# Two load buffers, ownership masks in two parts, and a new order of all five engines in a conditioned attention and expert layer

## The chip, the cores and the metric

The kernel runs on one core of a Trainium2 chip. Its five engines each work through their own list of instructions in order: TensorE (PE), VectorE (DVE), ScalarE (ACT), GpSimd (POOL) and SyncE (SP, which here only issues DMAs). They meet at semaphores alone. The metric is the device time of one execution in microseconds; lower is better.

## The reference

For each of 8 batches of 128 tokens of 512 values the layer computes, in float32:

```python
c = einsum(x, cond_weight[itok_B_3_7])                 # a 512x512 weight chosen for each batch
q, k, v = rope(c @ Wq), rope(c @ Wk), c @ Wv           # 32 query heads, 8 key groups, head size 16
ctx = softmax(q k / 4, causal) @ v
x1 = x + ctx @ Wo
y = x1 @ W.T + (x1 @ lora_A[labeler]) @ lora_B.T * 0.5 # labeler = itok_B_0_2, rank 32
base = y @ W_base.T + b_base
w = softmax(top2(y @ W_router.T))                      # 8 experts, 2 chosen for each token
out = x1 + base + sum_e w_e * (y @ A_e.T) @ B_e.T * 2  # rank 16
```

## The kernel before

Every float32 matrix product is made of three products of parts: each operand is split in a high part (rounded to the fast format, by a copy on ACT) and a low part (value minus high part, on DVE or POOL), and hi x hi, hi x lo and lo x hi are summed. So ahead of nearly each product on PE stand an ACT copy and a DVE or POOL subtraction.

**Start.** `first_loads` on SP asks for the ids, the LoRA factor, the four k-parts of the FFN weights, the turned input of batch 0 (`xt_raw`), the four parts of its condition weights (`cond_raw`), then w2 and the qkv weights. POOL makes the tables first (`tables()`: the identity matrix `ident`, the causal mask `later`, constants) and adds to the semaphore `tables_made` as each is ready. PE begins with `warm_up(16)`, sixteen products of `ident` with itself that wait for `tables_made`. Then come ten "fusions" (`fuse(0)` to `fuse(9)`), which multiply the second condition's weights into the FFN weights, spread between the first batches' own work.

**Batches.** Each batch f passes through `condition(f)` (c = x W, 12 products), `transpose_c`, `project_q`/`project_kv` (high and low), the rotation (DVE and POOL), `transpose_qk`, `scores_late`/`scores_early` with a maximum taken blockwise by DVE (`maxima_*`, `double_*`, `spread_maxima`) and subtracted on PE (`less_maxima`), the exponentials on ACT, `context`, `project_out`, `transpose_x1`, the FFN (`ffn_high`, `ffn_low_half`, `ffn_rank`), the choice of experts on DVE and `finish_*`. The stages of three batches are interleaved: while batch f is conditioned, f-1 is in its scores and f-3 in its FFN. The order is written out by hand, one list of calls for each engine.

**Loads in the steady state.** There is one `cond_raw` (1 MB) and one `xt_raw` (256 KB). `load_condition(g)` on SP waits until the low parts of batch g-1's weights and input have been made by POOL (`cond_lo`, `xt_lo`), and then issues both. ACT's `split_xt(g)` and `split_condition(g, ks)` wait for them and for `c_done`, and stand in ACT's list among the copies that PE needs sooner, such as `split_c`, which makes the high part of the turned c.

**Masks.** `owns()` on DVE derives from `ident` which rows belong to which head and block (eleven small instructions up to `after`). `mask` on PE, `split_k` on ACT and DVE, and the maxima need its results. It stands between `rotate_k(0)` and `split_q(0)`; `condition(1)` on PE waits for `split_q(0)` (`q_lo`), since both use the bank `y_ps`.

Lines in the rows that follow: L360 to L379 `tables`, L383 POOL `split_xt`, L388 `split_condition`, L520 any ACT copy, L831 any DVE low part, L836 to L861 `owns`, L902 late maxima, L952 `spread_maxima`, L1029 DVE `split_q`, L1347, L1348 and L1352 high and low products of a projection, L1358 transposes, L1372 and L1383 scores, L1418 `less_maxima`, L1458 to L1460 `condition`, L1625 to L1627 `fuse`, L1634 `warm_up`.

Of the kernel before, what the change touches and what calls it, by code (L numbers as in the profile page):

```python
# [5 lines left out]
ALU = mybir.AluOpType  # L6
# [9 lines left out]
P = 128  # L16
# [3 lines left out]
def build_program(nc, x, x_t, cond_ids, lora_ids, cond_w_t, w_qkv, w_o, cos, sin, w2, lora_a, lora_b, ffn_t, base_bias,  # L20
# [9 lines left out]
    BATCH, T, D = x.shape  # L30
# [27 lines left out]
    with ExitStack() as ctx:  # L58
# [25 lines left out]
        cond_raw = sb("cond_raw", [P, KT, D])  # L84
# [33 lines left out]


# [17 lines left out]
        xt_raw = sb("xt_raw", [P, KT, P])  # L137
# [45 lines left out]
        cond_in, xt_in, x_in, a_in = sem("cond_in"), sem("xt_in"), sem("x_in"), sem("a_in")  # L183
# [78 lines left out]
        def _(sp):  # L262
            def load_condition(g):
                n = sp.value_load(ids[0:1, g:g + 1], min_val=0, max_val=NCOND - 1)
                if g == 1:
                    sp.wait_ge(cond_lo_first, KT)
                else:
                    sp.wait_ge(cond_lo, KT * (g - 1))
                sp.wait_ge(xt_lo, g)
                sp.dma_start(cond_raw[:, :, :],  # L270
                             cond_w_t[bass.ds(n, 1), :, :].rearrange("a (k p) o -> p (a k) o", p=P)
                             ).then_inc(cond_in, 16)
                sp.dma_start(xt_raw[:, :, :], x_t[g:g + 1, :, :].rearrange("a (k p) s -> p (a k) s", p=P)
                             ).then_inc(xt_in, 16)
# [20 lines left out]
            def first_loads():  # L295
# [3 lines left out]
                for k in range(KT):  # L299
                    sp.dma_start(stage_ffn[:, k, :], ffn_t[k * P:(k + 1) * P, :]).then_inc(ffn_in[k], 16)  # L300
                sp.dma_start(xt_raw[:, :, :], x_t[0:1, :, :].rearrange("a (k p) s -> p (a k) s", p=P)
                             ).then_inc(xt_in, 16)
                sp.wait_ge(ids_in, 32)
                n = sp.value_load(ids[0:1, 0:1], min_val=0, max_val=NCOND - 1)
                for k in range(KT):
                    sp.dma_start(cond_raw[:, k:k + 1, :], cond_w_t[bass.ds(n, 1), k * P:(k + 1) * P, :]
# [29 lines left out]
            store(0)  # L336
            load_x(3)
            load_condition(6)
            store(1)
            load_x(4)  # L340
            load_a(4)
            load_condition(7)
            store(2)
            store(3)
            load_a(5)
            load_x(5)
            load_a(6)
# [10 lines left out]
        def _(pool):  # L358
# [22 lines left out]
            def split_xt(g):  # L381
                pool.wait_ge(xt_hi, g + 1)
                pool.tensor_tensor(xt.lo[:, :, :], xt_raw[:, :, :], f32(xt.hi[:, :, :]), ALU.subtract  # L383
                                   ).then_inc(xt_lo, 1)

            def split_condition(g, k):
                pool.wait_ge(cond_hi, KT * g + k + 1)
                pool.tensor_tensor(cond_w.lo[:, k, :], cond_raw[:, k, :], f32(cond_w.hi[:, k, :]), ALU.subtract  # L388
# [42 lines left out]

            tables()
            split_xt(0)
            split_condition(1, 0)
            split_xt(1)
            add_rotated(0, rope_q, 0, D)
            add_rotated(0, rope_k, D, KV)
            split_condition(1, 1)
            split_condition(1, 2)
            split_condition(1, 3)  # L440
            split_condition(2, 0)
            split_condition(2, 1)
            add_rotated(1, rope_q, 0, D)
            add_rotated(1, rope_k, D, KV)
            split_xt(2)
            split_condition(2, 2)
            split_condition(2, 3)
            split_output(0)
            split_output(1)
            split_output(2)  # L450
            split_output(3)
            split_condition(3, 0)
            split_experts()
            split_condition(3, 1)
            split_xt(3)
            add_rotated(2, rope_q, 0, D)
            split_a(0)
            add_rotated(2, rope_k, D, KV)
            split_condition(3, 2)
            split_condition(3, 3)  # L460
            add_bias(0)
            split_condition(4, 0)
            split_condition(4, 1)
            split_xt(4)
            add_rotated(3, rope_q, 0, D)
            add_x_base(0)
            add_rotated(3, rope_k, D, KV)
            split_condition(4, 2)
            split_a(1)
            split_condition(4, 3)  # L470
            split_a(2)
            split_condition(5, 0)
            add_out(0)
            split_condition(5, 1)
            add_bias(1)
            add_rotated(4, rope_q, 0, D)
            add_rotated(4, rope_k, D, KV)
            add_x_base(1)
            split_condition(5, 2)
            split_xt(5)  # L480
# [1442 lines left out]
```

## Time and profile before

| | |
|---|---|
| runs | 229.81, 230.97, 232.29 us; median 230.97 |
| the profiled execution | 230.24 us, span 228.5 us |
| PE busy | 208.4 us, 91% |
| DVE busy | 170.5 us, 75% |
| ACT busy | 111.6 us, 49% |
| POOL busy | 93.8 us, 41% |
| DMA | 21.11 MB, mean 92 GB/s |
| mean granted TensorE clock | 0.983 |

The span goes from the first instruction to the last; the device time has 1.7 us more around it. All durations below are from this one execution. "Idle before" in a row is the time that the engine stood ahead of that instruction, with the releaser that ended it.

### The profile page before, as it was taken

What the parts mean: (1) busy time and instruction counts of PE and PEld (TensorE: products, weight loads), DVE (VectorE), ACT (ScalarE), POOL (GpSimd) and SP (SyncE); (2) the same over time, 40 slices, a digit from 0 to 9 for tenths busy, and PEclk for the clock granted to TensorE, in tenths of its full rate; (3) what the DMA queues carried; (4) which work ended last, traced back from release to release, by engine and by line L of the source; (5) the groups of instructions that cost most, each with busy time, mean ns of one, the idle gap of its engine ahead of it and who ended that gap; (6) DMA issues with size and microseconds to landing.
All of it is one profiled execution on the core that took longest, in us unless ns stands there. A gap on an engine that the chain in (4) does not pass through costs nothing.

```text
span 228.5 us, 4740 instructions
## 1 busy us (share of the span) xinstructions
PE 208.4 (91%) x1687; PEld 163.2 (71%) x1687; DVE 170.5 (75%) x476; ACT 111.6 (49%) x255; POOL 93.8 (41%) x106
## 2 busy tenths in 40 slices
PE   6899949999899999999999599999999989699994
PEld 6778948786578777768787387867877766367784
DVE  1799492964988697968786587598769799867863
ACT  4697542667483457542743375529552641403210
POOL 6200670476986039408480639275820342001120
PEclk9999999999999999999999999999999999769999
DMA  5999707005102700361027002611200030003011
GB/s 134 345 402 353 265 0 232 3 0 180 52 0 59 230 2 6 80 222 46 1 57 262 8 1 57 214 65 46 60 11 3 1 92 14 1 0 95 0 47 46
DMA packets 18411, 21.11 MB, mean 92 GB/s; under 512 B 5844, under 2 KB 9940, under 8 KB 18388
## 3 DMA queue, kind: packets, MB, share of 16 engines
q1 hardware_dynamic: 18388, 20.81, 28.7%
q8 instruction: 13, 0.21, 0.4%
q14 instruction: 10, 0.08, 0.1%
HBM read 18.71 MB, written 2.10 MB: 91 GB/s over the span
## 4 chain that ended last, share of the span: by engine, by line
PE 63%; DVE 14%; ACT 7%; DMA 6%; issue 4%; SPq 3%; POOL 2%; DVEq 0%; POOLq 0%; ACTq 0%
PE bank L1347 12%; PE bank L1348 10%; PE bank L1352 9%; DMA xt_raw<-x_t 4%; PE bank L1442 3%; PE bank L1458 3%; DVE max_both L902 3%; PE bank L1372 3%; PE bank L1383 3%; PE bank L1358 3%; PE bank L1418 3%; DMA stage_b<-w 3%; ACT late L520 3%; PE bank L1460 2%; PE bank L1459 2%
## 5 line engine op out<-in xcount | busy, mean ns | idle before, releaser
L388 POOL TENSOR_TENSOR cond_w_lo<-cond_raw,cond_w_hi 128x512 fp32r<-128x512 f32 x28 | 35.9, 1290 | 44.5 <-ACT cond_w_hi L520 44.4
L407 POOL TENSOR_TENSOR rope_b<-rope_a,rope_b 128x512 f32<-128x512 f32 (+1 forms) x16 | 15.0, 946 | 30.6 <-DVE rope_b L997 30.6
L1347 PE MATMUL bank<-qkv_w_hi,c_t_hi 128*128 128x512 f32 (+1 forms) x64 | 21.3, 349 | 3.1 <-DVE c_t_lo L831 3.1
L902 DVE TRANSPOSE_TENSOR_REDUCE max_both<-bank 128x16 f32<-128x512 f32 x32 | 20.1, 684 | 5.1 <-PE bank L1392 5.1
L1347 PE MATMUL bank<-fused_w_hi,late 128*128 128x324 f32 (+2 forms) x68 | 21.1, 324 | 2.0 <-ACT late L520 2.0
L520 ACT ACTIVATE cond_w_hi<-cond_raw 128x512 fp32r<-128x512 f32 x32 | 19.6, 628 | 3.6 <-DMA cond_raw<-cond_w_t 2.4
L641 ACT ACTIVATE stage_a<-bank 128x512 f32<-128x512 f32 x32 | 16.6, 602 | 8.0 <-PE bank L1418 7.9
L1348 PE MATMUL bank<-qkv_w_lo,c_t_hi 128*128 128x512 f32 (+1 forms) x64 | 20.5, 336 | 0.0
L1348 PE MATMUL bank<-fused_w_lo,late 128*128 128x324 f32 (+2 forms) x68 | 19.9, 306 | 0.0
L1458 PE MATMUL bank<-cond_w_hi,xt_hi 128*128 128x512 f32 x32 | 13.5, 422 | 3.3 <-DVE q_t_lo L1029 2.5
L383 POOL TENSOR_TENSOR xt_lo<-xt_raw,xt_hi 128x512 fp32r<-128x512 f32 x8 | 10.3, 1288 | 15.0 <-ACT xt_hi L520 15.0
L520 ACT ACTIVATE late<-bank 128x512 fp32r<-128x512 f32 (+1 forms) x16 | 7.0, 437 | 19.2 <-PE bank L1583 11.6
L1347 PEld LDWEIGHTS bank<-qkv_w_hi,c_t_hi 128*128 128x128 f32 x64 | 12.0, 188 | 6.0 <-DVE c_t_lo L831 4.3
L1347 PEld LDWEIGHTS bank<-fused_w_hi,late 128*128 128x128 f32 x68 | 12.8, 188 | 4.2 <-issue 3.5
L520 ACT ACTIVATE stage_b<-bank 128x324 f32<-128x324 f32 (+1 forms) x10 | 5.2, 519 | 19.5 <-PE bank L1573 9.9
L1347 PE MATMUL bank<-shared,late 128*128 128x512 f32 x32 | 14.3, 446 | 0.0
L402 POOL TENSOR_TENSOR late<-a_raw,late 128x128 fp32r<-128x128 f32 x8 | 3.7, 462 | 24.7 <-ACT late L520 24.7
L1352 PE MATMUL bank<-qkv_w_hi,c_t_lo 128*128 128x512 f32 (+1 forms) x64 | 13.7, 338 | 0.0
L1348 PE MATMUL bank<-shared,late 128*128 128x512 f32 x32 | 13.5, 421 | 0.0
L416 POOL TENSOR_TENSOR x_bias<-x,bias_row 128x512 f32<-128x512 f32 x8 | 10.3, 1287 | 7.8 <-DVE out_sb L1118 7.8
L909 DVE TRANSPOSE_TENSOR_REDUCE bank<-bank 128x8 f32<-128x256 f32 x32 | 11.7, 433 | 2.4 <-PE bank L1392 1.9
L1352 PE MATMUL bank<-fused_w_hi,late 128*128 128x324 f32 (+2 forms) x68 | 13.4, 319 | 0.0
(168 smaller groups left out, 583.4 us busy)
## 6 DMA issues: line engine op xcount, KB each, us to landing
cond_raw<-cond_w_t SPq DMA_DIRECT2D x7, 1024.0 KB, 5.9
xt_raw<-x_t SPq DMA_DIRECT2D x8, 256.0 KB, 6.4
x_nat<-x SPq DMA_DIRECT2D x8, 256.0 KB, 2.7
out<-out_sb SPq DMA_DIRECT2D x8, 256.0 KB, 2.0
stage_a<-w_qkv SPq DMA_DIRECT2D x4, 384.0 KB, 7.0
stage_d<-ffn_t SPq DMA_DIRECT2D x4, 324.0 KB, 4.3
cond_raw<-cond_w_t SPq DMA_DIRECT2D x4, 256.0 KB, 5.3
stage_b<-w SPq DMA_DIRECT2D x4, 256.0 KB, 6.1
```

The costliest lines, as they stand in the source:

```text
L383: pool.tensor_tensor(xt.lo[:, :, :], xt_raw[:, :, :], f32(xt.hi[:, :, :]), ALU.subtract).then_inc(xt_lo, 1)
L388: pool.tensor_tensor(cond_w.lo[:, k, :], cond_raw[:, k, :], f32(cond_w.hi[:, k, :]), ALU.subtract).then_inc(cond_lo, 1)
L407: pool.tensor_tensor(qk[:, at:at + w], rope_a[:, at:at + w], rope_b[:, at:at + w], ALU.add).then_inc(qk_ready, 1)
L416: pool.tensor_tensor(x1_bias[:, :], x1[:, :], bias_row[:, :], ALU.add).then_inc(x1b_ready, 1)
L520: return nc.scalar.activation(out, in_, ACT.Copy, scale=scale)
L641: nc.scalar.activation(probs_t[j][:, LATE:QKV], s_ps[j][:, :], ACT.Exp).then_inc(exped, 1)
L902: nc.vector.tensor_reduce(max_both[:, j, :, :].rearrange("p a b -> p (a b)"), s_ps[j][:, :].rearrange("p (b s) -> p b s", s=TILE), AX_X, A ...
L909: nc.vector.tensor_reduce(max_block(t, 1)[:, j, :], s_ps[j][:, 0:LATE].rearrange("p (b s) -> p b s", s=TILE), AX_X, ALU.max, apply_transpo ...
L1347: nc.tensor.matmul(out, lhs.hi[:, k, :], rhs.hi[:, k, cols], start=(k == 0), stop=False)
L1348: nc.tensor.matmul(out, lhs.hi[:, k, :], rhs.lo[:, k, cols], start=False, stop=False)
L1352: mm = nc.tensor.matmul(out, lhs.lo[:, k, :], rhs.hi[:, k, cols], start=False, stop=(last and k == KT - 1))
L1458: nc.tensor.matmul(y_ps[:, :], xt.hi[:, k, :], cond_w.hi[:, k, :], start=(k == 0), stop=False)
```

## The change

1. **Two buffers for each load.** `cond_raw` becomes a pair: a buffer of its own, and the first 2048 columns of `stage_d`, the staging of the FFN weights, which is free once they are split (`ffn_lo`). `xt_raw` becomes two buffers. Batch g uses buffer g % 2, with a semaphore for each, and `load_condition(g)` waits for the splits of batch g-2.
2. **`owns()` is cut in two**, `owns_sums()` and `owns_copies()`. The new list calls one right after the other.
3. **New lists** for all five engines. On SP `load_condition(4)` comes ahead of `load_x(1)`, and each later one some places earlier.

```diff
-        cond_raw = sb("cond_raw", [P, KT, D])
...
+        cond_raw = [sb("cond_raw", [P, KT, D]), stage_d[:, 0:KT * D].rearrange("p (k n) -> p k n", k=KT)]
+        xt_raw = [sb(f"xt_raw{i}", [P, KT, P]) for i in range(2)]
...
             def load_condition(g):
                 n = sp.value_load(ids[0:1, g:g + 1], min_val=0, max_val=NCOND - 1)
                 if g == 1:
+                    sp.wait_ge(ffn_lo, KT)
+                elif g == 2:
                     sp.wait_ge(cond_lo_first, KT)
                 else:
-                    sp.wait_ge(cond_lo, KT * (g - 1))
-                sp.wait_ge(xt_lo, g)
-                sp.dma_start(cond_raw[:, :, :],
+                    sp.wait_ge(cond_lo, KT * (g - 2))
+                if g > 1:
+                    sp.wait_ge(xt_lo, g - 1)
+                sp.dma_start(cond_raw[g % 2][:, :, :],
...
             load_condition(3)
+            load_condition(4)
+            load_x(1)
             load_a(1)
-            load_x(1)
-            load_condition(4)
+            load_condition(5)
+            load_a(2)
             load_x(2)
-            load_a(2)
-            load_condition(5)
+            load_condition(6)
+            store(0)
             load_a(3)
...
+            split_xt(0)
             tables()
-            split_xt(0)
             split_condition(1, 0)
...
-            owns()
+            split_fused(4)
+            split_fused(5)
             split_q(0)
+            owns_sums()
+            owns_copies()
+            split_fused(6)
             split_k(0)
...
             condition(1)
+            fuse(7)
+            transpose_c(1)
             scores_late(0)
-            transpose_c(1)
-            fuse(7)
...
             scores_early(6)
+            transpose_x1(5)
             transpose_qk(7)
-            transpose_x1(5)
...
+            transpose_hidden(5)
             project_out_high(6)
-            transpose_hidden(5)
             turn_maxima(7, 1)
+            finish_high(5)
             project_out_low(6)
             less_maxima(7, 1)
-            finish_high(5)
```

What the lists give on the engines, at the three places that matter here. First POOL, right after its entry into the block, before (`ident`, `later` and `here` are tables, `xt_lo` the low part of the turned input):

```order
L360 MEMSET ident 128x128
L361 MEMSET later 128x256
L362 MEMSET here 128x128
L364 ISA
L364 AFFINE_SELECT ident<-ident 128x128
L369 AFFINE_SELECT later<-later 32x256 x4
```

and in the changed kernel:

```order
L389 TENSOR_TENSOR xt_lo<-xt_raw0,xt_hi 128x512
L366 MEMSET ident 128x128
L367 MEMSET later 128x256
L368 MEMSET here 128x128
L370 AFFINE_SELECT ident<-ident 128x128
L375 AFFINE_SELECT later<-later 32x256 x4
```

The low part of the input of batch 0, which came behind all the tables, is now ahead of them.

DVE, behind the rotation of batch 0, before (`own_*` to `after` are the masks, `q_t0_lo` the low part of the turned queries of batch 0):

```order
L836 TENSOR_REDUCE own_e<-ident 128x2
L838 TENSOR_REDUCE own_half<-ident 128x2
L840 TENSOR_REDUCE own_part<-ident 128x2
L842 TENSOR_REDUCE own_block<-ident 128x8
L844 TENSOR_REDUCE diagonal<-ident 128x32
L847 TENSOR_SCALAR cap<-own_half 128x4
L851 TENSOR_TENSOR part_sign<-own_part 128x1
L855 CAST here<-diagonal 128x32 x2
L857 TENSOR_SCALAR pick_max<-own_e,part_sign 128x128
L860 CAST ident_b<-ident 128x128
L861 CAST after<-later 128x256
L1029 SCALAR_TENSOR_TENSOR q_t0_lo<-bank7,q_t0_hi 128x512
```

and in the changed kernel:

```order
L1033 SCALAR_TENSOR_TENSOR q_t0_lo<-bank7,q_t0_hi 128x512
L838 TENSOR_REDUCE own_e<-ident 128x2
L840 TENSOR_REDUCE own_half<-ident 128x2
L842 TENSOR_REDUCE own_part<-ident 128x2
L844 TENSOR_REDUCE own_block<-ident 128x8
L846 TENSOR_REDUCE diagonal<-ident 128x32
L849 TENSOR_SCALAR cap<-own_half 128x4
L853 TENSOR_TENSOR part_sign<-own_part 128x1
L859 CAST here<-diagonal 128x32 x2
L861 TENSOR_SCALAR pick_max<-own_e,part_sign 128x128
L864 CAST ident_b<-ident 128x128
L865 CAST after<-later 128x256
```

The masks, unchanged in number, follow the queries instead of preceding them.

ACT, from the copy of c of batch 5 (`turn`) on, before (`xt_hi` and `cond_w_hi` belong to batch 6, `c_t_hi` is the high part of the turned c of batch 5, `stage_b` and `late<-stage_d` serve the FFN and the context):

```order
L520 ACTIVATE turn<-bank7 128x512
L520 ACTIVATE xt_hi<-xt_raw 128x512
L520 ACTIVATE cond_w_hi<-cond_raw 128x512
L520 ACTIVATE c_t_hi<-bank7 128x512
L520 ACTIVATE cond_w_hi<-cond_raw 128x512
L520 ACTIVATE stage_b<-bank6 128x512
```

and in the changed kernel:

```order
L526 ACTIVATE turn<-bank7 128x512
L526 ACTIVATE c_t_hi<-bank7 128x512
L526 ACTIVATE cond_w_hi<-cond_raw 128x512 x3
L526 ACTIVATE stage_b<-bank6 128x512
L526 ACTIVATE xt_hi<-xt_raw0 128x512
L526 ACTIVATE late<-stage_d 128x512
```

The high part of c now comes directly behind its copy, and what needs batch 6's loads stands behind it.

## Rows read from the trace of the kernel before

**Rows 1.** The page, busy time, share of the span and instructions of each engine

```profile
PE 208.4 (91%) x1687; PEld 163.2 (71%) x1687; DVE 170.5 (75%) x476; ACT 111.6 (49%) x255; POOL 93.8 (41%) x106
```

**Rows 2.** Waits of PE over the whole span: us in total, times, longest us

```profile
PE bank L1347 <- DVE c_t_lo L831: 3.1, 2, 2.3
PE bank L1458 <- DVE q_t_lo L1029: 2.5, 1, 2.5
PE bank L1347 <- ACT late L520: 2.0, 6, 0.9
```

**Rows 3.** POOL in time order: start us, us, engine, line, op, out<-in, count [idle before <-releaser]

```profile
0.74 0.20 POOL L360 MEMSET ident<- 128x128 f32 x1 [0.29 <-POOLq L1916]
...
1.58 0.29 POOL L364 TENSOR_SCALAR_AFFINE_SELECT ident<-ident 128x128 f32<-128x128 f32 x1 [0.24 <-POOL here L362]
...
9.90 1.29 POOL L383 TENSOR_TENSOR xt_lo<-xt_raw,xt_hi 128x512 fp32r<-128x512 f32 x1 [4.79 <-ACT xt_hi L520]
```

**Rows 4.** PE in time order, from its first product to the first projection

```profile
1.93 5.64 PE L1634 MATMUL bank<-ident 128*128 128x128 f32 x32 [1.93 <-POOL ident L364]
...
7.33 0.39 PE L1625 MATMUL bank<-shared,lora_bw_hi 128*128 128x324 f32 x1
...
10.62 0.31 PE L1625 MATMUL bank<-shared,lora_bw_hi 128*128 128x324 f32 x1
...
12.38 0.39 PE L1458 MATMUL bank<-cond_w_hi,xt_hi 128*128 128x512 f32 x1
...
22.75 0.40 PE L1347 MATMUL bank<-qkv_w_hi,c_t_hi 128*128 128x512 f32 x1
```

**Rows 5.** DVE in time order: first ownership sum, first query split, first maxima

```profile
28.57 0.28 DVE L836 TENSOR_REDUCE own_e<-ident 128x2 f32<-128x128 f32 x1
...
33.32 0.68 DVE L1029 SCALAR_TENSOR_TENSOR q_t_lo<-bank,q_t_hi 128x512 fp32r<-128x512 f32 x1
...
40.31 2.50 DVE L902 TRANSPOSE_TENSOR_REDUCE max_both<-bank 128x16 f32<-128x512 f32 x4
...
42.73 0.46 DVE L831 TENSOR_TENSOR fused_w_lo<-bank,fused_w_hi 128x324 fp32r<-128x324 f32 x1
```

**Rows 6.** PE in time order, from the seventh fusion product to the first subtracted maxima

```profile
29.76 0.39 PE L1625 MATMUL bank<-shared,late 128*128 128x324 f32 x1
...
34.26 0.47 PE L1458 MATMUL bank<-cond_w_hi,xt_hi 128*128 128x512 f32 x1 [2.48 <-DVE q_t_lo L1029]
...
37.22 0.51 PE L1372 MATMUL bank<-q_t_hi,k_pad_hi 32*128 32x256 f32 x8
...
38.37 0.66 PE L1358 MATMUL bank<-ident,turn 128*128 128x128 f32 x4
...
40.63 0.28 PE L1347 MATMUL bank<-qkv_w_hi,c_t_hi 128*128 128x256 f32 x1
...
45.57 0.50 PE L1418 MATMUL bank<-max_rows,pick_max 32*128 32x512 f32 x4 [0.41 <-DVE max_rows L952]
```

**Rows 7.** SP, ACT and PE in time order around 127 us

```profile
118.69 0.50 SPq L273 DMA_DIRECT2D xt_raw<-x_t  x1
...
127.19 0.63 ACT L520 ACTIVATE xt_hi<-xt_raw 128x512 fp32r<-128x512 f32 x1 [3.76 <-DMA xt_raw<-x_t]
...
128.25 0.58 ACT L520 ACTIVATE c_t_hi<-bank 128x512 fp32r<-128x512 f32 x1
...
129.60 0.50 PE L1347 MATMUL bank<-qkv_w_hi,c_t_hi 128*128 128x512 f32 x1 [2.31 <-DVE c_t_lo L831]
```

**Rows 8.** Cores: us from first to last instruction, mean granted TensorE clock

```profile
core 0: 228.5 us, clock 0.983
```

**Rows 9.** Windows near the end: us, PE busy (instructions), granted clock, DMA share, GB/s

```profile
194.00:196.00 2.00, 0.80 (x8) 1.00 0.00 0
...
198.00:200.00 2.00, 2.00 (x19) 0.50 0.00 0
```

**Rows 10.** PE in time order, the subtraction of maxima ahead of the slow stretch

```profile
195.70 0.51 PE L1418 MATMUL bank<-max_rows,pick_max 32*128 32x512 f32 x4 [1.20 <-DVE max_rows L952]
```

More of the change, by code:

```diff
@@ L451, in _ @@
             split_output(3)
-            split_condition(3, 0)
-            split_experts()
[L454 to L460, printed above, removed]
+            add_rotated(2, rope_q, 0, D)
+            add_rotated(2, rope_k, D, KV)
+            split_xt(3)
+            split_a(0)
+            split_condition(3, 3)
+            split_experts()
             add_bias(0)
+            split_a(1)
+            add_rotated(3, rope_k, D, KV)
+            add_rotated(3, rope_q, 0, D)
+            add_x_base(0)
             split_condition(4, 0)
@@ L666, in _ @@
             split_qkv(0)
+            split_fused(1)
             copy_c(0)
@@ L669, in _ @@
             split_qkv(2)
+            split_c(0)
             split_fused(2)
             split_qkv(3)
-            split_c(0)
+            split_condition(1, range(0, 2))
+            split_xt(1)
             split_fused(3)
-            split_condition(1, range(0, 1))
             split_fused(4)
-            split_xt(1)
-            split_condition(1, range(1, 3))
+            split_condition(1, range(2, 3))
             copy_v(0)
+            split_condition(1, range(3, 4))
             split_fused(5)
@@ L720, in _ @@
             exp_early(1)
+            split_condition(4, range(0, 1))
             split_hidden(0)
@@ L723, in _ @@
             split_c(3)
-            split_xt(4)
+            split_condition(4, range(1, 3))
+            split_context(1)
             empty_right(0)
-            split_condition(4, range(0, 2))
-            split_context(1)
-            split_a(1)
             copy_v(3)
@@ L731, in _ @@
             exp_late(2, range(2, PAIRS))
-            split_condition(4, range(2, 3))
+            split_condition(4, range(3, 4))
             split_x1(1)
             split_k(3)
-            split_condition(4, range(3, 4))
             split_q(3)
-            split_a(2)
+            split_xt(4)
             empty_left(1)
@@ L741, in _ @@
             split_hidden(1)
-            split_condition(5, range(0, 1))
             copy_c(4)
-            split_condition(5, range(1, 2))
+            split_xt(5)
             split_c(4)
+            split_condition(5, range(0, 2))
+            empty_right(1)
+            split_a(2)
             split_context(2)
-            empty_right(1)
             copy_v(4)
@@ L750, in _ @@
             exp_late(3, range(2, PAIRS))
-            split_condition(5, range(2, 3))
-            split_xt(5)
+            split_condition(5, range(2, 4))
             split_x1(2)
@@ L755, in _ @@
             split_q(4)
-            split_condition(5, range(3, 4))
+            split_a(3)
             empty_left(2)
@@ L761, in _ @@
             copy_c(5)
+            split_c(5)
+            split_condition(6, range(0, 3))
+            empty_right(2)
             split_xt(6)
-            split_condition(6, range(0, 1))
-            split_c(5)
-            split_condition(6, range(1, 2))
-            empty_right(2)
             split_context(3)
-            split_condition(6, range(2, 3))
             copy_v(5)
@@ L771, in _ @@
             exp_late(4, range(2, PAIRS))
-            split_a(3)
+            split_condition(6, range(3, 4))
             split_x1(3)
+            split_q(5)
             split_k(5)
-            split_q(5)
-            split_condition(6, range(3, 4))
             empty_left(3)
-            copy_c(6)
             exp_top(3)
             exp_early(4)
+            split_condition(7, range(0, 1))
+            split_hidden(3)
+            copy_c(6)
             split_c(6)
-            split_hidden(3)
-            split_condition(7, range(0, 2))
+            split_condition(7, range(1, 2))
+            split_a(4)
+            split_xt(7)
             empty_right(3)
-            split_condition(7, range(2, 3))
             split_context(4)
-            split_a(4)
             copy_v(6)
-            split_condition(7, range(3, 4))
             exp_late(5, range(2))
@@ L792, in _ @@
             split_x1(4)
-            split_xt(7)
             split_k(6)
+            split_condition(7, range(2, 3))
             split_q(6)
-            split_a(5)
+            split_condition(7, range(3, 4))
             empty_left(4)
@@ L799, in _ @@
             exp_early(5)
+            split_a(5)
             split_hidden(4)
```

254 lines of the change are left out of this document (124 added, 130 removed).

## The prediction, made before the changed kernel was run

> **What bounds the kernel now.** I read the page's busy shares first. TensorE (PE) is busy for 208.4 us of 228.5, no other engine for over 75% [rows 1]. So the span is PE's work plus about 20 us in which PE stands, and a change of order can only move those 20 us. The second view is the waits of PE. It shows no wait that comes back in every batch at any size: what matters is a few places, of which the largest are 2.5 us for the low part of the turned queries and 2.3 us for the low part of the turned condition output [rows 2]. The third is the timeline of the first 23 us. PE cannot start before POOL has made the identity matrix: it starts its sixteen warm-up products at 1.93, just after the select on `ident` that runs from 1.58 to 1.87 [rows 3, 4], and the first fusion product follows at 7.33. The last is the granted clock near the end: PE stands, and then runs at half clock [rows 8, 9].
>
> **1. POOL's first step: a loss of 7.2 us.** In the new order `split_xt(0)` stands ahead of `tables()`. POOL works in order, and `split_xt(0)` waits for the high part of the turned input, which comes off a DMA and five ScalarE copies. In the trace it starts at 9.90 after POOL has stood for 4.79 us, and takes 1.29 us, to 11.19 [rows 3]. Nothing in the change brings its data sooner. Only then come the memsets and the select, which takes from 0.74 to 1.87 = 1.13 us to deliver `ident` [rows 3]. So `ident` is there at 12.32 and PE starts at about 12.4 instead of 1.93: 10.45 us late. `warm_up(16)` is still the first thing on PE and still waits for `tables_made`, and it takes 7.33 - 1.93 = 5.40 us [rows 4]; fusion 0 starts at 17.8.
> Some of that is made up, as all weights have landed and been split meanwhile. A fusion with nothing to wait for takes 12.38 - 10.62 = 1.76 us [rows 4]; the condition product takes 37.22 - 34.26 = 2.96 us with its restart [rows 6], 2.85 without it; four transposes about 0.55 us. From fusion 0 to the first projection PE has five fusions, one condition and one set of transposes: 8.8 + 2.85 + 0.55 = 12.2 us, where the trace has 22.75 - 7.33 = 15.4 [rows 4]. The 3.2 us between them are waits on splits, gone when the splits are done first. `project_q_high(0)` then starts at 17.8 + 12.2 = 30.0 instead of 22.75: **+7.2**. The next things that could be late there are ScalarE and DVE, which now have the fused results to copy before the w2 and qkv splits: by their durations they end at 28.0 for a fusion that wants them at 28.2. That is no wait, but with no room; 0 to 0.5 us.
>
> **2. The ownership masks behind `split_q(0)`: a gain of 2.4 us.** Before, DVE works from 28.57 to 33.32 on the masks, and the low part of the queries waits behind them [rows 5], and with it the condition product of batch 1, which starts at 34.26 after 2.48 us [rows 6]. Fusion 6 began at 29.76 and lasts 1.76, so PE was free at 31.5: 2.7 us. In the new order the queries' low part (0.68) starts when ScalarE's copy is there (transposes, then 0.6), about 31.3 in the old times, so it is just in time: all 2.7 us are gained there, and the delay is 7.2 - 2.7 = 4.5 us. But the masks are not free now. They take 4.75 us on DVE from 38.5, then comes a fused split of 0.46 [rows 5] and the keys' low part of 0.6, so `scores_late(0)` can start at 44.2, while PE, which now does fusion 7 and the transposes first (38.7 + 2.96 + 1.76 + 0.5), is there at 43.9. The scores take 38.37 - 37.22 = 1.15 us [rows 6] and end at 45.4. The chain behind them (maxima 2.50, fold, turn, spread) went from 40.31 on DVE to 45.57 on PE [rows 5, 6] = 5.26 us, less the 0.46 of the fused split that is no longer in it = 4.8. `less_maxima(0, 0)` starts at 50.3 against 45.57: the delay is **+4.8** here. PE's own work between (40.63 to 45.16, 4.5 us) is shorter than the chain and hides.
>
> **3. Two buffers: a gain of 2.4 us.** The input and weights of batch 6 are asked for at 118.69, when POOL has let go of the single buffers; the copy of the input starts at 127.19, `c_t_hi` is behind it in ScalarE's queue at 128.25, and PE waits 2.31 us, with the restart 2.4, until 129.60 [rows 7]. This is the only batch in which a load is seen to hold PE [rows 2]: a 1.25 MB load takes 8.5 us, and a batch lasts over 20. In the new order `load_condition(6)` waits for the splits of batch 4 and stands behind `load_x(2)`, so its data has landed more than 10 us ahead; and `split_c(5)` stands ahead of the batch 6 copies, so it wouldn't be held even then. The other buffers gain nothing on PE. The SP queue in its new order has `load_a` behind `load_x`; the a-split that it feeds stands idle for microseconds, so 0.
>
> **4. The rest.** All other moves swap neighbours in batches where PE waits 0.2 us now and then. The one wait of 0.9 [rows 2] is at 185, where `transpose_x1(5)` now comes ahead of the queries. It frees 0.65 us, but the maxima chain of batch 6, right behind, ends at nearly the same time, so I take 0.2. For `finish_high(5)`, moved into a 0.4 us gap at 205, the exponentials of batch 7 end last either way: 0. Each such swap may also add a few tenths (`ffn_high(0, 1)` now waits for a DVE split): 1 us either way in all.
>
> **Sum:** +7.2 - 2.4 - 2.4 - 0.2 = +2.2 us. The profiled execution is 230.24, so 232.4; the median of the runs is 230.97, 0.7 above it, and I forecast **232.7**, between the two readings. A difference below 1% (2.3 us) can't be told from no change. My sum is 0.95%, just at that edge, so this case's chance is split in two halves.
>
> **Rivals.**
> *The clock near the end.* In the last batches PE stands (0.80 us busy in a window of 2), then gets 0.50, 1.2 GHz instead of 2.4 [rows 9]. The mean of 0.983 [rows 8] makes this worth 228.5 x 0.017 = 3.9 us at most, all in that one stretch. The idle pieces there, 1.20 us ahead of the last late subtraction [rows 10] and then 1.0 us for the exponentials, come from a chain of maxima that no move shortens, so I expect it again; but all before it shifts by 2 us, and a little less idle may leave the clock up: 232.4 - 3.7 = 228.7. Against it: the gaps of over 1 us stay. Chance 0.14.
> *The start is made good: faster.* The place is fusion 0 to `project_q_high(0)`. If PE's queue had slack that is called busy here, or the start were bound by loads, PE would catch up all 7.2 us, and the gains of 2.4, 2.4 and 0.2 stand alone: 225.2. It decides from where the delay at `project_q_high(0)` is under 5.0 us. Against it: in a fusion twelve products of 324 columns pass in 1.76 us, 147 ns each at a duration of 310 [rows 4], so they already overlap back to back. Chance 0.07.
> On this the Trainium skill, Perfetto Trace Analysis, "Identifying the Most-Contended Engine", warns that TensorE's busy share is a poor measure, since its instructions are pipelined, and has headroom judged by the share of weight loads. By that rule the slack is 29% (PEld 71%), and the result this rival's 225.2. The trace agrees that the durations overlap, but not that this leaves slack in those microseconds.
> *The double buffer does not help, or a new wait takes its place.* SP is one queue: if `load_condition(6)` is held by `load_x(2)` or by an a-load longer than I read, or ScalarE waits at a moved `split_a`, the 2.4 us stay or come back elsewhere: 234.8. The same size would come if half clock lasted into the fusions behind the late warm-up. Chance 0.17.
> *The order does not do what it says.* If `ident` were made ahead of the wait after all, this is the 225.2 again; the built order shows that it isn't, and I count it there.
>
> **Numbers.** My case 0.58 (half slower, half same), late wait 0.17 (slower), clock 0.14 (mostly same, -0.7%), made good 0.07 (faster), something else 0.04 (even). Slower 0.29 + 0.15 + 0.02 = 0.46; same 0.29 + 0.02 + 0.09 + 0.01 = 0.41; faster 0.05 + 0.07 + 0.01 = 0.13. The range goes from the clock rival, 228.6, to the late wait and 1 us of swaps, 235.8; the 225.2 is left out.
>
> **What the new profile would show.** PE's first product at 12.4, released by POOL `ident`, and `project_q_high(0)` at 30.0; if the first is near 2, all of this is wrong. `less_maxima(0, 0)` at 50.3, with short waits at the first scores. No wait over 0.5 us on a load anywhere, and PE 2.4 us ahead behind batch 6. In the last batches the waits of 1.2 and 1.0 us and some 7 us at half clock; a mean clock above 0.99 would mean the first rival. POOL's masks at 11 to 16 us hold nobody but PE.

## The result and the profile after

The changed kernel takes 231.84 us (median of four runs, 231.55 to 232.49), the kernel before in the same comparison 230.39 (226.69 to 232.29). The ratio is 1.015 with a 95% interval of 1.010 to 1.021: slower by about 1.5%, where 232.7 was forecast. The two medians stand only 0.6% apart: here and below, a ratio compares only those executions of each kernel that are within 1.5% of its fastest. The profiled execution took 231.55 us. The busy times of its page, the same line as in [rows 1]:

```profile
PE 205.6 (89%) x1687; PEld 162.3 (71%) x1687; DVE 169.3 (74%) x476; ACT 111.1 (48%) x255; POOL 94.6 (41%) x106
```

and its core, as in [rows 8]:

```profile
core 0: 229.8 us, clock 0.990
```

The same instructions are run, and PE is busy for 2.8 us less. The span is 1.3 us longer all the same, so PE stands for some 4 us more. The waits of PE of the changed kernel (us in total, times, longest us) say where:

```profile
PE bank L1639 <- POOL ident L370: 13.0, 1, 13.0
PE bank L1423 <- DVE max_rows L956: 1.8, 3, 1.3
PE bank L1352 <- ACT late L526: 1.4, 6, 0.2
PE bank L1352 <- DVE c_t_lo L833: 1.3, 2, 1.0
PE bank L1388 <- ACT stage_a L649: 1.0, 1, 1.0
```

Against [rows 2], the 2.5 us for the queries and the 2.3 us for batch 6 are gone, and the copies of `late` hold PE for at most 0.2 us instead of 0.9. In their place stands one wait of 13.0 us at the start, which was 1.93. POOL in time order shows its cause (columns as in [rows 3]):

```profile
10.34 1.31 POOL L389 TENSOR_TENSOR xt_lo<-xt_raw,xt_hi 128x512 fp32r<-128x512 f32 x1 [9.89 <-ACT xt_hi L526]
11.59 0.20 POOL L366 MEMSET ident<- 128x128 f32 x1
...
12.35 0.60 POOL L370 TENSOR_SCALAR_AFFINE_SELECT ident<-ident 128x128 f32<-128x128 f32 x1 [0.16 <-POOL here L368]
```

POOL now stands for 9.89 us with nothing done, subtracts, and only then makes `ident`. PE in time order, at the places of [rows 4, 6, 10]:

```profile
13.01 5.75 PE L1639 MATMUL bank<-ident 128*128 128x128 f32 x32 [13.01 <-POOL ident L370]
18.51 0.39 PE L1630 MATMUL bank<-shared,lora_bw_hi 128*128 128x324 f32 x1
...
30.77 0.40 PE L1352 MATMUL bank<-qkv_w_hi,c_t_hi 128*128 128x512 f32 x1
...
39.64 0.47 PE L1463 MATMUL bank<-cond_w_hi,xt_hi 128*128 128x512 f32 x1
...
50.97 0.50 PE L1423 MATMUL bank<-max_rows,pick_max 32*128 32x512 f32 x4
...
132.74 0.39 PE L1352 MATMUL bank<-qkv_w_hi,c_t_hi 128*128 128x512 f32 x1
...
197.71 0.51 PE L1423 MATMUL bank<-max_rows,pick_max 32*128 32x512 f32 x4 [1.28 <-DVE max_rows L956]
```

The delay against the kernel before at these places:

| place | before | after | delay |
|---|---|---|---|
| first product | 1.93 | 13.01 | +11.08 |
| `fuse(0)` | 7.33 | 18.51 | +11.18 |
| `project_q_high(0)` | 22.75 | 30.77 | +8.02 |
| `condition(1)` | 34.26 | 39.64 | +5.38 |
| `less_maxima(0, 0)` | 45.57 | 50.97 | +5.40 |
| projection ahead of batch 6's wait | 104.94 | 110.47 | +5.53 |
| projection that waited 2.31 | 129.60 | 132.74 | +3.14 |
| `less_maxima(7, 0)` | 195.70 | 197.71 | +2.01 |
| end of the span | 228.5 | 229.8 | +1.3 |

Read downwards, the differences are the sum as it was measured: +8.0 at the start, -2.6 for the masks, -2.4 for the buffers, -1.1 in the later batches, -0.7 near the end, and +0.1 between.

The wait of batch 6 went as follows. In the changed kernel the load is asked for at 103.76 (118.69 in [rows 7]), and ScalarE copies batch 5's output ahead of the new weights. SP's queue, then ScalarE:

```profile
103.76 0.50 SPq L279 DMA_DIRECT2D xt_raw<-x_t  x1
...
129.81 0.60 ACT L526 ACTIVATE c_t_hi<-bank 128x512 fp32r<-128x512 f32 x1 [0.96 <-PE bank L1363]
130.31 1.66 ACT L526 ACTIVATE cond_w_hi<-cond_raw 128x512 fp32r<-128x512 f32 x3
```

The last 0.7 us are gained behind `less_maxima(7, 0)`, where the clock is low for a shorter time. Windows of PE near the end (columns as in [rows 9]):

```profile
198.00:200.00 2.00, 0.89 (x6) 1.00 0.02 4
200.00:202.00 2.00, 1.78 (x21) 0.84 0.00 0
202.00:204.00 2.00, 2.00 (x6) 0.50 0.00 0
204.00:206.00 2.00, 2.00 (x10) 0.81 0.00 0
```

PE stands for 1.28 us and then 1.01 (1.20 and 1.01 before), and then gets 1.2 GHz for 3.4 us, where the trace of before had 6.8. That this is worth some 0.7 us fits the runs of the changed kernel: the one with a mean clock of 0.983 took 232.49 us, the three at 0.990 and 0.991 took 231.55 to 232.02.

### The profile page after: what moved, and what is told of

Same layout as the page of the kernel before. It is cut to its first block, busy times and chain, and to the rows that moved or that the text cites. A ratio compares the mean times of both kernels' runs of the same rounds, so it can differ in the third digit from the quotient of the medians.

```text
span 229.8 us, 4739 instructions
## 1 busy us (share of the span) xinstructions
PE 205.6 (89%) x1687; PEld 162.3 (71%) x1687; DVE 169.3 (74%) x476; ACT 111.1 (48%) x255; POOL 94.6 (41%) x106
## 4 chain that ended last, share of the span: by engine, by line
PE 80%; DVE 7%; ACT 5%; DMA 2%; issue 2%; POOL 1%; SPq 1%; DVEq 0%; POOLq 0%; ACTq 0%
PE bank L1352 13%; PE bank L1353 12%; PE bank L1357 12%; PE bank L1463 4%; PE bank L1447 4%; PE bank L1464 3%; PE bank L1465 3%; PE bank L1363 3%; PE bank L1423 3%; PE bank L1377 3%; PE bank L1639 3%; PE bank L1630 2%; DMA stage_d<-ffn_t 2%; PE bank L1631 2%; PE bank L1632 2%
## 5 line engine op out<-in xcount | busy, mean ns | idle before, releaser
L394 POOL TENSOR_TENSOR cond_w_lo<-stage_d,cond_w_hi 128x512 fp32r<-128x512 f32 x16 | 21.2, 1334 | 22.1 <-ACT cond_w_hi L526 22.1
L413 POOL TENSOR_TENSOR rope_b<-rope_a,rope_b 128x512 f32<-128x512 f32 (+1 forms) x16 | 14.1, 896 | 38.2 <-DVE rope_b L1001 38.2
L1352 PE MATMUL bank<-fused_w_hi,late 128*128 128x324 f32 (+2 forms) x68 | 21.0, 322 | 1.4 <-ACT late L526 1.4
L394 POOL TENSOR_TENSOR cond_w_lo<-cond_raw,cond_w_hi 128x512 fp32r<-128x512 f32 x12 | 15.3, 1285 | 13.5 <-ACT cond_w_hi L526 13.5
L1639 PE MATMUL bank<-ident 128*128 128x128 f32 x32 | 5.7, 362 | 13.0 <-POOL ident L370 13.0
L833 DVE TENSOR_TENSOR late<-bank,late 128x512 fp32r<-128x512 f32 (+1 forms) x16 | 7.7, 482 | 9.9 <-ACT late L526 9.9
L1639 PEld LDWEIGHTS bank<-ident 128*128 128x128 f32 x32 | 5.6, 274 | 13.0 <-POOL ident L370 13.0
L654 ACT ACTIVATE stage_a<-bank 128x256 f32<-128x256 f32 x32 | 9.7, 390 | 9.3 <-PE bank L1423 9.3
L1352 PE MATMUL bank<-shared,late 128*128 128x512 f32 x32 | 14.2, 444 | 0.0
L526 ACT ACTIVATE late<-stage_d 128x512 fp32r<-128x512 f32 x8 | 5.1, 636 | 17.8 <-DVE stage_d L982 17.8
```

Source lines behind the costliest of these rows:

```text
L394: pool.tensor_tensor(cond_w.lo[:, k, :], cond_raw[g % 2][:, k, :], f32(cond_w.hi[:, k, :]), ALU.subtract).then_inc(cond_lo, 1)
L413: pool.tensor_tensor(qk[:, at:at + w], rope_a[:, at:at + w], rope_b[:, at:at + w], ALU.add).then_inc(qk_ready, 1)
L526: return nc.scalar.activation(out, in_, ACT.Copy, scale=scale)
L1352: nc.tensor.matmul(out, lhs.hi[:, k, :], rhs.hi[:, k, cols], start=(k == 0), stop=False)
L1639: nc.tensor.matmul(d_ps[:, 0:P], ident[:, :], ident[:, :], start=True, stop=True)
```

## The experiments

**The start.** The first experiment takes the one suspected loss out of the changed kernel.

```diff
+            tables()
             split_xt(0)
-            tables()
             split_condition(1, 0)
```

> The changed kernel with one pair of lines swapped: tables() ahead of split_xt(0) on POOL, as before the change. Theory (the late identity matrix costs what PE's start lost by project_q_high(0), 30.77 against 22.75, and nothing makes it good later): PE starts at 1.9 and project_q_high(0) at 22.8, so 8.0 us less than the changed kernel's 231.55, about 223.5, 3% faster than the kernel before. Rival (PE would have caught up anyway, as the loads or DVE bind the first 50 us): 3 us less or fewer, 228.5 or more. The half clock near the end may add or take 1.7 us in either case.

It took 223.73 us (four runs, 223.49 to 224.13), a ratio of 0.973 to the kernel before (0.966 to 0.980). PE in time order at its start:

```profile
1.93 5.38 PE L1639 MATMUL bank<-ident 128*128 128x128 f32 x32 [1.93 <-POOL ident L370]
7.06 0.40 PE L1630 MATMUL bank<-shared,lora_bw_hi 128*128 128x324 f32 x1
...
10.71 0.42 PE L1630 MATMUL bank<-shared,lora_bw_hi 128*128 128x324 f32 x1 [1.44 <-DVE shared L833]
...
13.05 0.40 PE L1463 MATMUL bank<-cond_w_hi,xt_hi 128*128 128x512 f32 x1
```

PE starts at 1.93 again. Of the 11.1 us, 7.7 arrive at `project_q_high(0)` (23.12 against 30.77), since the fusions now meet waits on splits, such as the 1.44 at 10.71. All of that 7.7 is still there at `less_maxima(7, 0)`: 189.98 against 197.71. Nothing in 170 us absorbs it, and two lines of one engine's list decide between 1.5% slower and 2.7% faster.

The same swap, put into the kernel before:

```diff
-            tables()
             split_xt(0)
+            tables()
```

> The kernel before with only that pair swapped: split_xt(0) ahead of tables(). Theory: +8 us at project_q_high(0) and at the end, about 238 us. Rival (the delay is partly absorbed by the old waits at 34 us and 127 us): the wait of 2.5 us for the low part of the queries and that of 2.3 us for the turned c shrink, total +3 to +5 us.

238.43 us (236.48 to 240.29), ratio 1.034 (1.025 to 1.043). PE starts at 12.99, `project_q_high(0)` at 31.74 (+9.0), and the waits of 2.48 and 2.04 us for the queries and for batch 6 remain. So the late start does not pay for itself by hiding the other waits. Its profiled execution had one more stretch of half clock, at about 44 us behind a wait, so its size is read less surely than its sign.

Is it the identity matrix that PE needs at the start, or only the warm-up? This is the changed kernel with `ident` as late as it is there, but without the warm-up:

```diff
-            warm_up(16)
             fuse(0)
```

> The changed kernel (identity matrix still late) without warm_up(16), so that PE's first work is fusion 0, which needs no identity matrix; nothing of the result depends on the warm-up. Theory: only the warm-up ties PE's start to the late matrix. Fusion 0 starts at 7 us with its first split, PE has its identity in time for transpose_c(0), and some products run at half clock first: 231.8 - 8.0 + 1 to 2 of half clock, 225 to 226. Rival: the fusions and the condition product wait for their splits or for POOL, and the gain is under 4 us: 228 or more.

224.07 us (223.40 to 225.38), ratio 0.978 (0.971 to 0.984). PE in time order at its start:

```profile
6.84 0.61 PE L1630 MATMUL bank<-shared,lora_bw_hi 128*128 128x324 f32 x1 [6.84 <-DVE shared L833]
7.25 0.47 PE L1631 MATMUL bank<-shared,lora_bw_hi 128*128 128x324 f32 x1
7.52 0.47 PE L1632 MATMUL bank<-shared,lora_bw_lo 128*128 128x324 f32 x1
```

The first fusion starts at 6.84, released by its own weights. Its products stand 0.27 us and more apart until 13.4 and 0.15 from there; 324 columns in 0.27 us are 1.2 GHz. In the first experiment the same products, behind the warm-up, stand 0.15 apart wherever they don't wait. The profile's clock column does not show the difference, it has 1.00 in both. A window of the kernel without the warm-up (columns as in [rows 9]):

```profile
8.00:10.00 2.00, 1.18 (x3) 1.00 1.01 367
```

Yet `project_q_high(0)` starts at 23.71, only 0.6 behind the first experiment, and the whole is 0.3 us behind it by medians whose ranges overlap: fusions at the wider spacing use time in which those at the closer one wait for splits. So only the sixteen warm-up products tied PE to POOL, and they are worth a few tenths here.

**The masks.** The kernel before, with the masks behind the queries and nothing else:

```diff
             rotate_k(0)
-            owns()
             split_q(0)
+            owns()
             split_k(0)
```

> The kernel before with one move only: the masks behind split_q(0) on DVE, PE's order as before (scores_late(0) right behind condition(1)). Theory: the masks take 2.2 us in their new place, as POOL is mostly idle beside them, so that the first scores wait little and 1.5 to 2.5 us are gained. Rival (the masks take 4.75 us wherever they stand, as my prediction had it): scores_late(0) waits 2 us for the keys, and only 0.4 us is gained.

227.38 us (225.05 to 230.74), ratio 0.990 (0.982 to 0.998). In the trace `condition(1)` starts at 31.68 instead of 34.26, and `less_maxima(0, 0)` at 44.41 instead of 45.57. The masks take 2.13 us there (31.34 to 33.47), as they do in the changed kernel, and not the 4.75 us of [rows 5], and `scores_late(0)` does not wait for the keys. With the moves of the neighbours on ScalarE, DVE and PE that belong to this place:

```diff
+            copy_c(1)
             split_fused(6)
-            copy_c(1)
+            split_fused(7)
             split_c(1)
...
-            split_fused(7)
...
+            split_fused(5)
+            split_q(0)
             owns()
-            split_q(0)
+            split_fused(6)
             split_k(0)
-            split_fused(5)
-            split_fused(6)
+            split_fused(7)
             split_c(1)
             maxima_late(0)
-            split_fused(7)
...
             condition(1)
+            fuse(7)
+            transpose_c(1)
             scores_late(0)
-            transpose_c(1)
-            fuse(7)
```

> The kernel before with the masks behind split_q(0) on DVE, fused splits 5 and 6 where the changed kernel has them, and fuse(7) and transpose_c(1) ahead of scores_late(0) on PE. Theory: condition(1) starts 2.6 us earlier and the gain is kept, -2.5 us in all. Rival of my prediction (the masks give back 0.3 us at the first subtraction of maxima, as a chain of 4.8 us on DVE is longer than PE's work): less_maxima(0, 0) gains only 2.3 us. Second rival: all is given back by the wait at 127 us, 0.

227.55 us (226.08 to 228.52), ratio 0.988 (0.979 to 0.996). `condition(1)` starts at 31.50, `less_maxima(0, 0)` at 44.01. The neighbours' order gives 0.4 us at that place, and nothing that the times can tell.

The theory that the gain is kept did not hold in these two kernels: of the 2.76 us at `condition(1)` only 1.56 reach `less_maxima(0, 0)` (1.16 of 2.58 without the neighbours), where the changed kernel keeps its 2.6. ScalarE and PE of the kernel with the neighbours show where the first part goes:

```profile
31.91 0.62 ACT L520 ACTIVATE k_pad_hi<-bank,own_e 128x128 fp32r<-128x128 f32 x2 [1.40 <-DVE own_part L840]
32.43 0.63 ACT L520 ACTIVATE cond_w_hi<-cond_raw 128x512 fp32r<-128x512 f32 x1
...
34.47 0.50 PE L1458 MATMUL bank<-cond_w_hi,xt_hi 128*128 128x512 f32 x1 [0.62 <-POOL cond_w_lo L388]
```

ScalarE's copy of the keys waits for the masks, which are now later, and the copy of the last part of batch 1's weights stands behind it. `condition(1)` starts earlier and then waits for that part, and 1.96 us of the gain are left. In the changed kernel `split_condition(1, range(3, 4))` stands ahead of `split_q(0)` on ScalarE and that wait is gone. That ScalarE's order alone keeps this part was not tried, and the other 0.4 us, lost on the way to `less_maxima(0, 0)`, were not taken apart.

Why do the same eleven instructions take 4.75 us in one place and 2.13 in another? DVE in the kernel before, in time order, and under it POOL in the same stretch:

```profile
29.73 0.73 DVE L847 TENSOR_SCALAR cap<-own_half 128x4 f32<-128x4 f32 x1
30.37 0.15 DVE L851 TENSOR_TENSOR part_sign<-own_part 128x1 f32<-128x1 f32 x1
30.44 1.36 DVE L855 CAST here<-diagonal 128x32 bf16<-128x32 f32 x2
...
31.92 1.28 DVE L860 CAST ident_b<-ident 128x128 bf16<-128x128 f32 x1
...
29.14 3.97 POOL L388 TENSOR_TENSOR cond_w_lo<-cond_raw,cond_w_hi 128x512 fp32r<-128x512 f32 x3
```

Three of DVE's small instructions are long, and POOL runs three subtractions of 1.32 us without a gap. The long ones end at 30.46, 31.80 and 33.20, the subtractions at 30.46, 31.79 and 33.11, if the 3.97 us are split evenly. It looks as if each waited for a subtraction to end. The test holds POOL back in the kernel before and leaves DVE's order as it is:

```diff
             add_rotated(0, rope_k, D, KV)
+            pool.wait_ge(owns_made, 12)
             split_condition(1, 1)
```

> The kernel before with the masks in their old place, but POOL's three split_condition(1, 1) to (1, 3) held until the masks are done. Theory (each small copy or scalar instruction of the masks waits for a subtraction of POOL that is under way): the masks take 2.2 us on DVE instead of 4.75, cap, part_sign, here, pick_max and ident_b 0.15 to 0.3 us each. Rival (the slow ones are slow by their form or by their first use): 4.75 us again. The total moves by under 2 us either way, as the condition of batch 1 now waits for POOL.

One execution, 230.24 us. DVE and POOL of this kernel in time order:

```profile
29.62 0.15 DVE L848 TENSOR_SCALAR cap<-own_half 128x4 f32<-128x4 f32 x1
...
29.75 0.25 DVE L856 CAST here<-diagonal 128x32 bf16<-128x32 f32 x2
...
30.12 0.21 DVE L861 CAST ident_b<-ident 128x128 bf16<-128x128 f32 x1
...
30.61 3.79 POOL L388 TENSOR_TENSOR cond_w_lo<-cond_raw,cond_w_hi 128x512 fp32r<-128x512 f32 x3 [1.55 <-DVE after L862]
```

The masks take 2.1 us (28.44 to 30.54), in their old place. Only POOL's neighbour changed, so it was the neighbour. `condition(1)` starts at 31.50 with its wait of 2.48 us gone, as in the kernels that move the masks. 1.5 us of it are left at `less_maxima(0, 0)` (44.07) and 1.6 at the projection ahead of which PE waits for batch 6 (128.00 instead of 129.60); then a stretch of half clock from 129.4 to 132.8, which the trace of before lacks, takes them. One execution can't say what the version is worth.

**The buffers.** The kernel before with two buffers and their waits, and every order as it was:

```diff
-        cond_raw = sb("cond_raw", [P, KT, D])
+        cond_raw = [sb("cond_raw", [P, KT, D]), stage_d[:, 0:KT * D].rearrange("p (k n) -> p k n", k=KT)]
-        xt_raw = sb("xt_raw", [P, KT, P])
+        xt_raw = [sb(f"xt_raw{i}", [P, KT, P]) for i in range(2)]
...
```

> The kernel before with two buffers for the condition weights and turned inputs and their waits for batch g-2, all orders as before. Theory: the load of batch 6 is issued at about 114 behind load_x(3) instead of 118.3, and lands at 122.5, ahead of its use: PE's wait of 2.3 us before the projection of batch 5 is gone, -2.4 us. Rival (the buffers do nothing without the new orders, as SP's queue holds the load): 0.

227.03 us (226.74 to 228.86), ratio 0.990 (0.982 to 0.998). The wait of 2.31 us is gone (the projection starts at 126.93 instead of 129.60), and `less_maxima(7, 0)` is 2.7 us earlier (192.98). The other waits of PE are as they were. The opposite test takes the kernel of the first experiment and gives it the waits of a single buffer and SP's order of before:

```diff
                 if g == 1:
-                    sp.wait_ge(ffn_lo, KT)
-                elif g == 2:
                     sp.wait_ge(cond_lo_first, KT)
                 else:
-                    sp.wait_ge(cond_lo, KT * (g - 2))
-                if g > 1:
-                    sp.wait_ge(xt_lo, g - 1)
+                    sp.wait_ge(cond_lo, KT * (g - 1))
+                sp.wait_ge(xt_lo, g)
...
```

> e1_tables_first with the waits of the single buffer (load of batch g only when batch g-1 is split) and SP's order of before, all other orders new. Theory (the buffers are worth 2.4 us, and split_c(5) ahead of the copies of batch 6 saves part of it even without them): +0.5 to +2.4 us against e1_tables_first. Rival (the new ACT order alone removes the wait, the buffers are worth nothing there): 0.

229.47 us (ten runs, 227.66 to 230.72), ratio 1.003 (0.998 to 1.007): 5.7 us slower than with the buffers, over twice what they gave alone. SP's order changed along with the waits, so the two are not told apart. ScalarE and PE of this kernel in time order around the place where it is lost:

```profile
146.53 0.63 ACT L523 ACTIVATE cond_w_hi<-stage_d 128x512 fp32r<-128x512 f32 x1 [3.92 <-DMA stage_d<-cond_w_t]
147.07 0.26 ACT L523 ACTIVATE late<-bank 128x128 fp32r<-128x128 f32 x1
147.22 0.59 ACT L523 ACTIVATE turn<-bank 128x512 f32<-128x512 f32 x1
...
147.87 1.12 PE L1360 MATMUL bank<-ident,turn 128*128 128x128 f32 x4 [2.87 <-ACT turn L523]
```

In the order of before, the copy of batch 5's output stood behind batch 6's late load. In the new order that place has no wait (125.66 against 125.05 with the buffers), but one batch later ScalarE's copies of batch 7's weights stand ahead of `turn`. ScalarE waits 3.92 us for the load, PE 2.87 us for `turn`, and PE then runs at half clock for 3.4 us. By `project_q_high` of the next batch 5.1 us are lost (152.35 against 147.22). An order of ScalarE's that assumes early loads makes a late one dearer.

**The clock near the end.** If the two gaps are what brings the clock down, filling them should keep it up. In the version with the tables first, eight products of 256 columns go into the second gap:

```diff
             less_maxima(7, 0)
+            keep_busy(8)
             scores_early(7)
```

> e1_tables_first with 8 products of 256 columns that nobody reads, between less_maxima(7, 0) and scores_early(7), where PE stands 1.0 us. Theory (the clock falls because PE stands twice, 1.28 and 1.0 us): with one gap filled the clock stays full in most executions, -1.5 us. Rival (the first gap of 1.3 us alone decides): the clock falls as before, 0.

223.92 us (222.37 to 224.80), no better than without the fill, and its four executions had mean clocks of 1.00, 0.98, 1.00 and 0.98: it keeps full clock in half of them. The next one also fills the first gap, with eight products of 324 columns on a bank whose sum is open; they add batch 5's LoRA terms again, so batch 5's output differs.

```diff
             ffn_rank(5, 1, right_ps(5))
+            fill_right(8)
             less_maxima(7, 0)
```

> e6 with 8 more products of 324 columns ahead of less_maxima(7, 0), where PE stands 1.28 us; they add LoRA terms of batch 5 again, so that its output differs. Theory: the clock stays at full, mean 1.00, -1.7 to -3.4 us against e1_tables_first. Rival (the matrix engine's clock falls for another reason than the gaps): mean 0.98 to 0.99 as before, 0.

222.17 us (221.93 to 223.58), ratio 0.971 (0.965 to 0.976), clocks of 0.998 to 1.00 in three executions and 0.992 in the one of 223.58. Last, the same with a stationary tile of zeros in those eight products, so that the sum is unchanged, beside a second run of the version without fills:

```diff
+                pool.memset(nothing_raw[:, :], 0.0).then_inc(zeroed, 1)
+                pool.wait_ge(zeroed, 9)
+                pool.tensor_copy(nothing[:, :], nothing_raw[:, :]).then_inc(zeroed, 1)
...
+            def fill_right(n):
+                pe.wait_ge(zeroed, 10)
+                for _ in range(n):
+                    nc.tensor.matmul(right_ps(5)[:, 0:HALF], nothing[:, :], lora_g[:, HALF:FFN], start=False, stop=False)
...
+            fill_right(8)
             less_maxima(7, 0)
+            keep_busy(8)
             scores_early(7)
```

> e1_tables_first with both late gaps of PE filled by products that change nothing: 8 with an all-zero stationary tile into the bank of batch 5's FFN ahead of less_maxima(7, 0), and 8 nobody reads behind it. Theory (the gaps of 1.28 and 1.0 us let the clock fall): mean clock 0.998 to 1.00, 1.5 us less than e1_tables_first on the same chip, about 222.2. Rival (a product with zeros does not keep the clock up, or the executions scatter as with one gap filled): 0 to 0.7 us less.

> e1_tables_first once more, on the chip of e9_tables_first_filled, for the comparison: 223.7 us, a mean clock of 0.98 to 0.992.

With the fills 222.16 us (222.00 to 222.25), ratio 0.970 (0.966 to 0.975); without them 223.83 (223.32 to 224.99), ratio 0.977 (0.972 to 0.982). Windows of PE in the version without fills:

```profile
190.00:192.00 2.00, 0.88 (x5) 1.00 0.01 4
192.00:194.00 2.00, 1.93 (x18) 0.54 0.00 0
```

and the same windows in the version with them:

```profile
190.00:192.00 2.00, 1.86 (x14) 1.00 0.02 4
192.00:194.00 2.00, 1.78 (x22) 1.00 0.00 0
```

Without fills PE stands for over half of the first window and gets 0.54 in the second; with the gap filled the clock is 1.00 in both. The fills are worth 1.7 us, and they take the scatter away: 0.25 us between the lowest and the highest run. This version beats the kernel before by 3.0%, and the changed kernel by some 4% (222.16 against 231.84, taken on another chip).

## Why the prediction came out as it did

**Step 1, the start.** The mechanism was right, the term was 0.8 us too small: +8.0 instead of +7.2. Nearly all of it is in when `ident` is there. ScalarE's copies ended 0.44 us later than in [rows 3] (`xt_lo` starts at 10.34 instead of 9.90). The memsets and selects up to `ident` took 1.36 us instead of the 1.13 read there, as the select alone took 0.60 for 0.29; DVE subtracts and ScalarE copies beside it at 12 us, where at 1.5 DVE did nothing and ScalarE only loaded its table, but no run took that apart. From fusion 0 to the first projection the trace has 12.26 us, where 12.2 was worked out from durations: the waits on splits did vanish once PE came late. The first experiment confirms the term from the other side, at 7.7 us.

**Step 2, the masks.** At `condition(1)` the gain is 8.02 - 5.38 = 2.64 us for 2.7 forecast. The step that failed is what came behind. I let the masks keep the 4.75 us of [rows 5] wherever they stand, and from that worked out that the keys' low part would hold `scores_late(0)` and give 0.3 us back. They took 2.13, the scores did not wait, and the delay stayed at 5.4. The price was POOL's: with POOL held back, the same instructions took 2.1 us in their old place. The rows of DVE pointed to it ahead of time, as a 128x4 operation took 0.73 us beside a 128x1 one of 0.15. The error was small only because it lay almost wholly beside PE's own work. What the prediction left out as well is ScalarE: its copy of the keys waits for the masks, which gave back 0.8 us where the old order of its list was kept, and nothing in the changed kernel.

The Trainium skill, SBUF — State Buffer, "SBUF: two separate sides", describes a pair of ports that DVE and GpSimd share: a DVE instruction in a 2-port performance mode, or one with two inputs in SBUF beside a GpSimd instruction that reads SBUF, and a GpSimd instruction shut each other out for a whole instruction, and the one that starts second is blocked until the other ends. The traces agree for `cap`, `here` and `ident_b`: they took 0.73 to 1.36 us beside POOL and 0.15 to 0.25 us with POOL held, and they ended with its subtractions; the mode of an instruction is not in the trace. `part_sign` and `pick_max` took 0.15 and 0.27 us in the kernel before, but each began within 0.1 us of the end of a subtraction (30.46 and 31.79), so they don't show whether they would have waited.

**Step 3, the buffers.** 5.53 - 3.14 = 2.39 us, as forecast, and the same change alone took out the same wait. "The other buffers gain nothing on PE" holds for the old orders only. With the new ones the version with a single buffer's waits and SP's old order lost 5.7 us, 2.87 of it in a wait that the kernel before does not have. The sum was not touched by this, since it priced the two together; a price for the buffers by themselves would have been wrong in one of the two directions.

**Step 4, the rest.** -1.1 us up to `less_maxima(7, 0)` instead of -0.2. The wait of 0.86 at 185 did go, and gained little, as expected: the delay falls from 2.37 at `less_maxima(6, 0)` (179.12, now 181.49) only to 2.10 at `less_maxima(6, 1)`. The rest came a few tenths at a time between 130 and 180. That it is the orders and not the buffers follows from the experiment with two buffers alone: its lead over the changed kernel falls from 5.56 us (131.55 against 137.11, fifth batch) to 4.73 (192.98 against 197.71). Which of the swaps gave it was not tried.

**The clock.** The case taken was that it falls again as before. It fell, after gaps of 1.28 and 1.01 us, but for half as long, which is worth some 0.7 us. How long it stays low is not fixed by the kernel: with the tables first it was 3.4 us in one trace and 6.8 in another of the same kernel. The rival that it stays up did not come in this kernel; it does once the gaps are filled. The mean clock of 0.990 is just where the prediction drew its line for that rival, and the windows, not the mean, say that it fell.

**The rivals of the start.** That PE would catch up all of the delay, and with it the 225.2 tied to the share of weight loads, did not come: 8.0 us were left at the first projection, and 9.0 in the swap put into the kernel before. What PE got back up to there was waits on splits, not slack in its work. No new wait above 0.5 us came behind the start; the one of 1.03 at 65.13 was 0.79 before. So the sum was about +1.3 instead of +2.2: +0.8 for the start, -0.3 for what was not given back, -0.9 for the orders, -0.7 for the clock, and +0.2 in pieces. That the forecast of 232.7 came within 0.9 us of the 231.84 is in part luck: the start was sized too small, and the masks, the orders and the clock too dear, and the two sides offset each other in part. The four executions of the kernel before took from 226.69 to 232.29 us, so the place that the forecast started from is less sure than either.

## What to carry to other kernels

Read each engine's list from its first wait: what stands behind it is as late as the wait, whoever needs it. Here a table that one engine makes in 1 us stood behind a wait of 10 and cost the whole program 8, more than all the good moves together gave. And before a duration is taken to another place, look at what the neighbours were doing while it was measured: a small instruction that is much longer than its like is waiting.

## What the runs showed of the hardware

- Small copies and a small scalar operation on DVE (`here`, `ident_b`, `cap`) wait for a POOL subtraction of 128x512 that is running: 0.73 to 1.36 us instead of 0.15 to 0.25. Its reductions of 128x128 did not: the two beside the first subtraction took 0.38 and 0.37 us, and 0.38 and 0.36 with POOL held.
- Two idle pieces of PE, 1.20 or 1.28 and 1.01 us, went ahead of a fall to 1.2 GHz that lasted 3.4 or 6.8 us, also in two traces of the same kernel. With both filled the clock column stays at 1.00; products with a stationary tile of zeros did this as well as others.
- PE's first products, with nothing ahead of them, stood 0.27 us and more apart from 6.84 to 13.46 and then 0.15, with a clock column of 1.00 throughout. The kernel with the sixteen warm-up products and early tables was only 0.3 us faster than the one with neither, because what follows them waits for splits anyway.
